# Attention over 64 units on one core: the third quarter of the next query projection goes ahead of the first head's output product

## The chip, the cores and the metric

The kernel runs on one core of a Trainium2 chip. The metric is the device time of one execution in microseconds (us), from which everything on the host is left out. Matrix products run on TensorE (PE in the rows; PEld is its load of weights, which overlaps the product before), elementwise work on VectorE (DVE), ScalarE (ACT) and GpSimd (POOL), and DMAs are issued by SyncE (SP) and ScalarE.

## What is computed

Four layers, each added to its input `x` of 8 x 128 tokens by 512: two linear layers with low-rank adapters chosen per batch, a linear layer with quantised weights, and attention with a paged cache. The attention takes nearly all the time:

```
q = rope(rmsnorm(x @ Wq.T)); k = rope(rmsnorm(x @ Wk.T)); v = x @ Wv.T     # 32 query heads, 8 key heads, D = 128
k_all = concat([k_cache[block_table], k]); v_all = concat([v_cache[block_table], v])   # 512 + 128 keys
probs = softmax(where(valid, q @ k_all.T * SCALE, -1e30))
x = x + (probs @ v_all) @ Wo.T
```

## The kernel before, in words

After a prologue of about 150 us for the first three layers, the attention is done in 64 units, one for each pair of a key head (8) and a batch (8). A unit has 4 query heads of 128 tokens, 640 keys in 5 tiles of 128, and 4 output products. Every fp32 operand is split in a high and a low part, and each product is three matmuls (`three`, L813 to L815: high x high, high x low, low x high; which of them is called low in a row depends on the side).

The units are pipelined by hand. The loop of period j on every engine works on unit j + 1 (projections `pkv` and `pq` of keys, values and queries; rotation), unit j (scores `sc` of 4 heads, mask, maximum, exponential), unit j - 1 (transposes `pt` of the probabilities, split into `ph` and `pl`, product with the values in `py`) and unit j - 2 (last value tile, split of `py` into `oh` and `ol`, output products `po` of the 4 heads, each scaled and added to `acc`). The order on each engine is written out; semaphores alone tie the engines together.

The names that the text uses:
- On TensorE: `project_kv`, `project_q(u, first, last)` (input chunks first to last of the query projection, 3 matmuls of 512 columns each, into the bank `pq`), `score(u, h)` (6 matmuls of 320 columns into `sc`; waits until the maximum of the head before has been taken, `masked`), `turn_probs(u, n)` (4 transposes into one of the two banks of `pt`; needs `pl` of tile n - 2), `attend(u, n)` (3 matmuls into `py`; needs `pl` of tile n), `output(u, h)` (3 matmuls into `po`; for h = 0 it waits for `o_lo`, that is for `ol`; for each h it waits for `added`, the sum that reads the bank before).
- On VectorE (order of one period): maximum of head 0 (L1314), `vnl`, the rotary products of the new key (L1343), their sum `kr` (L1347, both operands in SBUF), `ol`, `pl` of tile 0, maximum of head 1, `add(j-2, 0)` (L1389), `pl` of tile 1, the three rotary products of `pq` (L1328 to L1330), maximum of head 2, `add(j-2, 1)`, and so on. All the low parts have L1114, all the high parts on ScalarE L505.
- On GpSimd: `vl` (L448, values), `w_low` (L455, a chunk of the next key head's weights, in periods 2 to 57), `kl` (L442), the rotary sum of the queries (L437), and small ones.
- On ScalarE in this stretch: `vnh`, `vh`, `oh`, `ph` of tile 0, the high part of `w_half`, exponential of head 0, `ph` of tile 1, and so on.

Of the kernel before, what the change touches and what calls it, by code (L numbers as in the profile page):

```python
# [64 lines left out]
def program(nc, x_t, ids0, ids1, codebook, table, lens, w0_t, b0, a0, bm0, w1_t, b1, a1, bm1,  # L65
# [4 lines left out]
    with ExitStack() as ctx:  # L70
# [109 lines left out]
        def row_bank(b):  # L180
            return sc[:, b % 2, :] if b < B // 2 else po[:, :]
# [29 lines left out]
        def wait(eng, name, value):  # L211
            if value > 0:
                eng.wait_ge(S[name], value)

        def there(u):
            return 0 <= u < UNITS
# [594 lines left out]
        def _(pe):  # L811
            def three(bank, hi, lo, mhi, mlo, first, last):
                pe.matmul(bank, hi, mhi, start=first, stop=False)  # L813
                pe.matmul(bank, hi, mlo, start=False, stop=False)  # L814
                return pe.matmul(bank, lo, mhi, start=False, stop=last)  # L815
# [48 lines left out]
            def chunk(g, o):  # L864
                wait(pe, "xl_new", 4 * g + o - 5)
                if g == 1 and o == 0:
                    pe.wait_ge(S["x1_lo"], C)
                if g == 2 and o == 0:
                    pe.wait_ge(S["w1_lo"], C)
                if g >= 2 and o == 0:  # L870
                    pe.wait_ge(S["xl_new"], 4 * (g - 1))
                if g == 4:
                    pe.wait_ge(S["weff_lo"], o + 1)
                for c in range(C):
                    mm = base(g, o, c)
                if g >= 4:
                    mm.then_inc(S["chunk_done"], 1)
# [16 lines left out]
            def turn_rows(b):  # L894
                pe.wait_ge(S["x3_done"], 4 * (b // 4 + 1))
                if b == 0:
                    pe.wait_ge(S["xl_new"], 5 * C)
                if b == B // 2:
                    pe.wait_ge(S["xl_new"], 6 * C)
                if b % (B // 2) >= 2:  # L900
                    wait(pe, "rows_done", b - 1)
                if b > B // 2:
                    wait(pe, "rows_done", b)
                for c in range(C):
                    mm = pe.transpose(row_bank(b)[:, c * P:(c + 1) * P], acc[:, b, c * P:(c + 1) * P], ident[:, :])
                mm.then_inc(S["rows_turned"], 1)

            def project(u, bank, lo, hi, first, last):
                w = w_half[(u // B) % 2]
                for c in range(first, last):  # L910
                    cols = slice(c * (WQKV // C) + lo, c * (WQKV // C) + hi)
                    mm = three(bank, x_unit[:, u % 2, 0, c, :], x_unit[:, u % 2, 1, c, :], w[:, 0, cols], w[:, 1, cols],
                               c == 0, c == C - 1)
                return mm

            def project_kv(u):
                if there(u):
                    if u < 2:
                        pe.wait_ge(S["x_first_lo"], C)
                        pe.wait_ge(S["w0_lo"], C)  # L920
                    else:
                        pe.wait_ge(S[f"ld_xu{u % 2}"], 16 * (u // 2))
                    if u == 0:
                        pe.wait_ge(S["weff_lo"], C)
                    if u >= B and u % B == 0:
                        pe.wait_ge(S["w_lo"], u - B + 1 + WQKV // WCHUNK)
                    wait(pe, "vnew_lo", u)
                    wait(pe, "k_roped", u)
                    wait(pe, "kt_lo", u)
                    project(u, pkv[:, 0:2 * D], REP * D, (REP + 2) * D, 0, C).then_inc(S["kv_done"], 1)  # L930

            def project_q(u, first, last):
                if there(u):
                    if first == 0:
                        wait(pe, "q_lo", u)
                    mm = project(u, pq[:, :], 0, REP * D, first, last)
                    if last == C:
                        mm.then_inc(S["q_done"], 1)
# [9 lines left out]
            def turn_k(u):  # L948
                if there(u):
                    pe.wait_ge(S["k_roped"], u + 1)  # L950
                    pe.wait_ge(S["vnew_lo"], u + 1)
                    pe.transpose(turned_k, kr[:, :], ident[:, :]).then_inc(S["k_turned"], 1)

            def score(u, h):
                if there(u):
                    p = u % 2
                    if h == 0:
                        pe.wait_ge(S["q_lo"], u + 1)
                        pe.wait_ge(S["k_lo"], u + 1)
                        pe.wait_ge(S["kt_lo"], u + 1)  # L960
                        if u == 0:
                            pe.wait_ge(S["rows_done"], B // 2)
                    wait(pe, "masked", REP * u + h)
                    q = slice(h * T, (h + 1) * T)
                    for s in range(2):
                        keys = slice(s * KH, (s + 1) * KH)
                        mm = three(sc[:, s, 0:KH], qh[:, p, q], ql[:, p, q], kh[:, p, keys], kl[:, p, keys], True, True)
                    mm.then_inc(S["s_done"], 1)
# [14 lines left out]
            def attend(u, n):  # L983
                if there(u):
                    k = KT * u + n
                    if n == 0:
                        pe.wait_ge(S["v_lo"], u + 1)
                        pe.wait_ge(S["vnew_lo"], u + 1)
                        wait(pe, "o_lo", u)
                    if k == 0:  # L990
                        pe.wait_ge(S["xl_new"], 5 * C + 3)
                    pe.wait_ge(S["p_lo"], k + 1)
                    hi, lo = (vh[:, u % 2, n, :], vl[:, u % 2, n, :]) if n < CT else (vnh[:, u % 3, :], vnl[:, u % 3, :])
                    three(py[:, :], hi, lo, ph[:, k % RING, :], pl[:, k % RING, :], n == 0, n == KT - 1)\
                        .then_inc(S["attended"], 1)

            def output(u, h):
                if there(u):
                    if h == 0:
                        pe.wait_ge(S["o_lo"], u + 1)  # L1000
                        if u == 0:
                            pe.wait_ge(S["w0_lo"], len(W0_PARTS))
                            pe.wait_ge(S["rows_done"], B)
                        elif u % B == 0:
                            pe.wait_ge(S["w_lo"], u)
                    wait(pe, "added", REP * u + h)
                    q = slice(h * T, (h + 1) * T)
                    cols = slice(WQKV + h * DM, WQKV + (h + 1) * DM)
                    w = w_half[(u // B) % 2]
                    three(po[:, :], oh[:, q], ol[:, q], w[:, 0, cols], w[:, 1, cols], True, True).then_inc(S["wo_done"], 1)  # L1010
# [62 lines left out]
            for j in range(0, PERIODS):  # L1073
                project_kv(j + 1)
                if j == 0:
                    chunk(5, 2)
                score(j, 0)
                if j == 0:
                    chunk(5, 3)
                attend(j - 2, 4)  # L1080
                turn_probs(j - 1, 0)
                turn_probs(j - 1, 1)
                project_q(j + 1, 0, 2)
                score(j, 1)
                if j == 1:
                    turn_rows(4)
                output(j - 2, 0)
                project_q(j + 1, 2, 3)
                turn_probs(j - 1, 2)
                project_q(j + 1, 3, C)  # L1090
                attend(j - 1, 0)
                score(j, 2)
                turn_k(j + 1)
                if j == 1:
                    turn_rows(5)
                output(j - 2, 1)
                attend(j - 1, 1)
                turn_probs(j - 1, 3)
                score(j, 3)
                if j == 1:  # L1100
                    turn_rows(6)
                output(j - 2, 2)
                turn_q(j + 1)
                turn_probs(j - 1, 4)
                attend(j - 1, 2)
                attend(j - 1, 3)
                if j == 1:
                    turn_rows(7)
                output(j - 2, 3)
# [463 lines left out]
```

## Time and profile before

| | us |
|---|---|
| median of 3 runs | 1230.92 |
| lowest, highest | 1230.68, 1231.44 |
| profiled execution, its own time | 1231.31 |
| its span from first to last instruction | 1229.6 |

Of the profile, TensorE is busy 97% of the span, its weight loads 84%, VectorE 79%, ScalarE 68%, GpSimd 47%. A matmul's end is modelled, so the rows of matmuls touch even where TensorE has waited a little; the rows of weight loads show the waits. In the order of time, a number in brackets is the idle time of that engine ahead of the instruction, with the instruction that ended it.

### The profile page before, as it was taken

The numbers are of one execution on the slowest core, as the hardware profiler recorded it, in microseconds if no ns is written. First come the engines' busy times: TensorE is split into PE (matmuls) and PEld (weight loads), VectorE is DVE, ScalarE is ACT, GpSimd is POOL, SyncE is SP. The second block draws the span as 40 slices with busy tenths as digits, with TensorE's granted clock in tenths as the row PEclk, the third lists the DMA queues.
The fourth block names the chain that finished last, engine by engine and source line by source line (L and its number), as shares of the span: only waits on it lengthen the run. The fifth ranks groups of instructions, "written<-read, shape, count | busy, mean of one in ns | idle before, by whom it ended". The sixth has DMA issues, their size and how long they took to land.

```text
span 1229.6 us, 22271 instructions
## 1 busy us (share of the span) xinstructions
PE 1192.1 (97%) x6848; PEld 1034.5 (84%) x6848; DVE 969.8 (79%) x2011; ACT 831.8 (68%) x2257; POOL 581.5 (47%) x667
## 2 busy tenths in 40 slices
PE   6987899999999999999999999999999999999997
PEld 4766788888888888888888888888888888888885
DVE  5874478888888888888888888888888888888885
ACT  3225677777777777777777777777777776776772
POOL 5998434444444444444444444444444444443330
PEclk9998999999999999999999999999999999999998
DMA  8567888733333333333333333334333334333310
GB/s 305 204 208 233 232 266 275 226 91 88 108 108 95 104 81 99 108 104 94 98 81 108 107 98 101 84 96 108 107 92 106 77 103 108 101 87 89 84 52 26
DMA packets 209720, 151.87 MB, mean 124 GB/s; under 512 B 139833, under 2 KB 179002, under 8 KB 207554
## 3 DMA queue, kind: packets, MB, share of 16 engines
q1 hardware_dynamic: 42514, 114.52, 28.9%
q10 hardware_dynamic: 166768, 34.88, 13.7%
q8 instruction: 56, 0.92, 0.3%
q0 software_dynamic: 320, 1.05, 0.2%
q14 instruction: 62, 0.51, 0.1%
HBM read 144.11 MB, written 39.86 MB: 150 GB/s over the span
## 4 chain that ended last, share of the span: by engine, by line
PE 90%; POOL 5%; DVE 2%; ACT 1%; issue 1%; DMA 1%; ACTq 0%; DVEq 0%; POOLq 0%
PE pt L979 11%; PE sc L813 6%; PE sc L814 6%; PE sc L815 6%; PE py L813 6%; PE py L815 6%; PE py L814 6%; PE po L813 6%; PE po L815 5%; PE po L814 5%; PE pq L815 5%; PE pq L813 5%; PE pq L814 5%; PE pkv L813 2%; PE pkv L815 2%; PE pkv L814 2%
## 5 line engine op out<-in xcount | busy, mean ns | idle before, releaser
L505 ACT ACTIVATE ph<-pt 128x512 fp32r<-128x512 f32 x320 | 190.2, 595 | 117.4 <-PE py L815 83.5
L1114 DVE TENSOR_TENSOR pl<-pt,ph 128x512 fp32r<-128x512 f32 x320 | 218.7, 683 | 43.3 <-ACT ph L505 43.3
L1389 DVE SCALAR_TENSOR_TENSOR acc<-po,inv_total,acc 128x512 f32<-128x512 f32 x256 | 191.3, 747 | 7.0 <-PE po L815 6.4
L813 PE MATMUL sc<-kh,qh 128*128 128x320 f32 x512 | 163.7, 320 | 3.5 <-DVE ql L1114 2.3
L416 POOL TENSOR_SCALAR k_mean<-sums 128x1 f32<-128x1 f32 x64 | 12.2, 190 | 322.9 <-ACT squares L610 322.8
L814 PE MATMUL sc<-kl,qh 128*128 128x320 f32 x512 | 158.6, 310 | 0.0
L815 PE MATMUL sc<-kh,ql 128*128 128x320 f32 x512 | 158.1, 309 | 0.0
L1314 DVE CUSTOM_DVE_ANT_0 probs<-sc,mask_u 128x640 f32<-128x640 f32 x128 | 104.7, 818 | 60.5 <-PE sc L815 60.5
L1314 DVE CUSTOM_DVE_ANT_0 w_first<-sc,mask_u 128x640 f32<-128x640 f32 x128 | 104.8, 819 | 57.2 <-PE sc L815 57.2
L437 POOL TENSOR_TENSOR w_first<-w_first 128x512 f32<-128x512 f32 x64 | 82.8, 1294 | 81.4 <-DVE w_first L1330 81.4
L657 ACT ACTIVATE w_first<-w_first,shift,q_scale 128x640 f32<-128x640 f32 x128 | 118.2, 924 | 4.3
L657 ACT ACTIVATE probs<-probs,shift,q_scale 128x640 f32<-128x640 f32 x128 | 118.2, 923 | 4.2
L448 POOL TENSOR_TENSOR vl<-v_raw,vh 128x512 fp32r<-128x512 f32 x64 | 82.9, 1295 | 79.8 <-ACT vh L505 79.8
L813 PE MATMUL po<-w_half,oh 128*128 128x512 f32 x256 | 113.1, 442 | 5.0 <-DVE acc L1389 2.6
L813 PE MATMUL pq<-w_half,x_unit 128*128 128x512 f32 x256 | 111.9, 437 | 0.0
L442 POOL TENSOR_TENSOR kl<-k_raw,kh 128x512 fp32r<-128x512 f32 x64 | 82.8, 1294 | 60.9 <-ACT kh L505 60.9
L813 PE MATMUL py<-ph,vh 128*128 128x512 f32 x256 | 106.1, 414 | 0.0
L813 PEld LDWEIGHTS sc<-kh,qh 128*128 128x128 f32 x512 | 96.7, 189 | 9.1 <-DVE ql L1114 2.5
L815 PE MATMUL pq<-w_half,x_unit 128*128 128x512 f32 x256 | 101.9, 398 | 0.0
L814 PEld LDWEIGHTS sc<-kl,qh 128*128 128x128 f32 x512 | 96.6, 189 | 5.5
L815 PE MATMUL po<-w_half,ol 128*128 128x512 f32 x256 | 101.2, 395 | 0.0
L814 PE MATMUL po<-w_half,oh 128*128 128x512 f32 x256 | 101.1, 395 | 0.0
(258 smaller groups left out, 3331.7 us busy)
## 6 DMA issues: line engine op xcount, KB each, us to landing
kv_batch<-in_pages SPq DMA_DIRECT2D x128, 256.0 KB, 3.8
x_unit<-x_parts SPq DMA_DIRECT2D x62, 512.0 KB, 4.3
w_raw_u<-in_w_units SPq DMA_DIRECT2D x56, 320.0 KB, 4.7
k_raw<-kv_batch ACTq DMA_DIRECT2D x64, 256.0 KB, 3.5
v_raw<-kv_batch ACTq DMA_DIRECT2D x64, 256.0 KB, 2.7
mask_u<-mask_rows SPq DMA_DIRECT2D x64, 256.0 KB, 3.3
x_parts<-parts SPq DMA_DIRECT2D x6, 512.0 KB, 4.9
w_first<-in_w_units SPq DMA_DIRECT2D x1, 2560.0 KB, 9.1
```

The lines of the kernel that those rows point to most:

```text
L437: pool.tensor_tensor(qr[:, :, :], q1[:, :, :], q2[:, :, :], ALU.add).then_inc(S["q_roped"], 1)
L442: pool.tensor_tensor(kl[:, u % 2, 0:L], k_raw[:, :], kh[:, u % 2, 0:L], ALU.subtract)\
L448: pool.tensor_tensor(vl[:, u % 2, :, :], v_raw[:, :, :], vh[:, u % 2, :, :], ALU.subtract)\
L505: return act.activation(dst, src, ACT.Copy, **kw)
L657: act.activation(probs[p][:, h, :], probs[p][:, h, :], ACT.Exp, bias=shift[:, p, h:h + 1], scale=q_scale[:, p, h:h + 1], accum_out=total[: ...
L813: pe.matmul(bank, hi, mhi, start=first, stop=False)
L814: pe.matmul(bank, hi, mlo, start=False, stop=False)
L815: return pe.matmul(bank, lo, mhi, start=False, stop=last)
L979: mm = pe.transpose(pt[:, k % 2, h * T:(h + 1) * T], probs[u % 2][:, h, n * P:(n + 1) * P], ident[:, :])
L1114: return dve.tensor_tensor(dst, src, hi, ALU.subtract)
L1314: dve.tensor_tensor_reduce(out=probs[p][:, h, :].rearrange("p (s k) -> p s k", s=2), in0=sc[:, :, 0:KH], in1=mask_u[:, p, :].rearrange("p ...
L1389: dve.scalar_tensor_tensor(out=acc[:, u % B, :], in0=po[:, :], scalar=inv_total[:, u % 2, h:h + 1], in1=acc[:, u % B, :], op0=ALU.mult, op ...
```

## The change

In each period, TensorE's `project_q(j + 1, 2, 3)` is issued ahead of `output(j - 2, 0)` and no longer behind it.

```diff
                 score(j, 1)
                 if j == 1:
                     turn_rows(4)
+                project_q(j + 1, 2, 3)
                 output(j - 2, 0)
-                project_q(j + 1, 2, 3)
                 turn_probs(j - 1, 2)
                 project_q(j + 1, 3, C)
                 attend(j - 1, 0)
```

On TensorE, in period 3, between the scores of head 1 and the transposes of tile 2 (`w_half` holds the weights; waits are semaphores, `o_lo` is given by VectorE's `ol`, `added` by its sum into `acc`, `p_lo` by its `pl`):

```order
 L815 MATMUL sc<-kh,ql 128x320
+L813 MATMUL pq<-w_half,x_unit 128x512
+L814 MATMUL pq<-w_half,x_unit 128x512
+L815 MATMUL pq<-w_half,x_unit 128x512
 L813 MATMUL po<-w_half,oh 128x512 [waits added,o_lo]
 L814 MATMUL po<-w_half,oh 128x512
 L815 MATMUL po<-w_half,ol 128x512
-L813 MATMUL pq<-w_half,x_unit 128x512
-L814 MATMUL pq<-w_half,x_unit 128x512
-L815 MATMUL pq<-w_half,x_unit 128x512
 L979 MATMUL pt<-ident,probs 128x128 [waits p_lo]
```

The three products of `pq` stand ahead of the wait instead of behind the three of `po`. It is the same in the periods 2 to 62; in the periods 0 and 1 there is no `output`, from 63 on no projection.

On VectorE, at the same place in the program, from `kr` to the maximum of head 2 (`wo_done` is given by TensorE's `po`, `q_done` by the last `pq`, `s_done` by the scores):

```order
L1347 TENSOR_TENSOR kr<-k 128x128 [waits k_parts]
L1114 TENSOR_TENSOR ol<-py,oh 128x512 [waits o_hi]
L1114 TENSOR_TENSOR pl<-pt,ph 128x512 [waits p_hi]
L1314 ISA w_first,mx<-sc,mask_u 128x640 [waits s_done,shifted]
L1314 ISA mx 128x1
L1389 SCALAR_TENSOR_TENSOR acc<-po,inv_total,acc 128x512 [waits rows_done,added,wo_done,inv_done]
L1114 TENSOR_TENSOR pl<-pt,ph 128x512 [waits p_hi]
L1328 TENSOR_TENSOR w_first<-pq,tabs 128x512 [waits q_roped,q_done]
L1329 TENSOR_TENSOR w_first<-pq,tabs 128x4x64
L1330 TENSOR_TENSOR w_first<-pq,tabs 128x4x64
L1314 ISA w_first,mx<-sc,mask_u 128x640 [waits s_done,shifted]
```

Nothing moves there, nor on ScalarE, GpSimd or SyncE.

## Rows read from the trace of the kernel before

**Rows 1.** Page: busy time of each engine; granted clock of TensorE, in 40 slices
```profile
PE 1192.1 (97%) x6848; PEld 1034.5 (84%) x6848; DVE 969.8 (79%) x2011; ACT 831.8 (68%) x2257; POOL 581.5 (47%) x667
...
PEclk9998999999999999999999999999999999999998
```

**Rows 2.** Waits of weight loads, 165 to 1190: total us, times, longest us
```profile
PEld po L813 <- DVE ol L1114: 12.2, 61, 0.4
```

**Rows 3.** Order of time, TensorE, one period: start us, duration us, engine, line, operation [idle]
```profile
608.76 0.31 PE L815 MATMUL sc<-kh,ql 128*128 128x320 f32 x1
...
609.00 0.19 PEld L813 LDWEIGHTS po<-w_half,oh 128*128 128x128 f32 x1 [0.20 <-DVE ol L1114]
609.00 0.50 PE L813 MATMUL po<-w_half,oh 128*128 128x512 f32 x1
...
609.34 0.39 PE L814 MATMUL po<-w_half,oh 128*128 128x512 f32 x1
...
609.80 0.40 PE L813 MATMUL pq<-w_half,x_unit 128*128 128x512 f32 x1
...
610.49 0.60 PE L979 MATMUL pt<-ident,w_first 128*128 128x128 f32 x4
```

**Rows 4.** Order of time, TensorE, the same step behind the scores of head 3
```profile
615.86 0.31 PE L815 MATMUL sc<-kh,ql 128*128 128x320 f32 x1
...
616.24 0.39 PE L814 MATMUL po<-w_half,oh 128*128 128x512 f32 x1
616.47 0.39 PE L815 MATMUL po<-w_half,ol 128*128 128x512 f32 x1
616.70 0.60 PE L945 MATMUL pq<-ident,w_first 128*128 128x128 f32 x4
```

**Rows 5.** Order of time, weight loads: the first and the last of the 61
```profile
170.22 0.19 PEld L813 LDWEIGHTS po<-w_half,oh 128*128 128x128 f32 x1 [0.22 <-DVE ol L1114]
...
1182.88 0.19 PEld L813 LDWEIGHTS po<-w_half,oh 128*128 128x128 f32 x1 [0.41 <-DVE ol L1114]
```

**Rows 6.** Order of time, what leads to ol in that period
```profile
606.03 0.28 ACT L505 ACTIVATE vnh<-pkv 128x128 fp32r<-128x128 f32 x1 [1.26 <-PE py L815]
...
606.90 1.30 POOL L448 TENSOR_TENSOR vl<-v_raw,vh 128x512 fp32r<-128x512 f32 x1 [1.21 <-ACT vh L505]
...
607.30 1.04 DVE L1347 TENSOR_TENSOR kr<-k 128x128 f32<-128x128 f32 x1
...
608.27 0.68 DVE L1114 TENSOR_TENSOR ol<-py,oh 128x512 fp32r<-128x512 f32 x1
...
608.50 1.57 POOL L455 TENSOR_TENSOR w_half<-w_raw_u,w_half 128x640 fp32r<-128x640 f32 x1 [0.30 <-ACT w_half L505]
```

**Rows 7.** The instructions of kr's line: ns least/median/most, first and last start us
```profile
L1347 DVE TENSOR_TENSOR kr<-k x64: 291/1039/1256, 119.8 to 1181.0; 128x128 f32<-128x128 f32 x64
```

**Rows 8.** Order of time, VectorE behind ol in that period
```profile
608.87 0.67 DVE L1114 TENSOR_TENSOR pl<-pt,ph 128x512 fp32r<-128x512 f32 x1
...
610.21 0.74 DVE L1389 SCALAR_TENSOR_TENSOR acc<-po,inv_total,acc 128x512 f32<-128x512 f32 x1
610.87 0.68 DVE L1114 TENSOR_TENSOR pl<-pt,ph 128x512 fp32r<-128x512 f32 x1
611.83 0.69 DVE L1328 TENSOR_TENSOR w_first<-pq,tabs 128x512 f32<-128x512 f32 x1 [0.28 <-PE pq L815]
...
613.51 0.82 DVE L1314 CUSTOM_DVE_ANT_0 probs<-sc,mask_u 128x640 f32<-128x640 f32 x1 [0.33 <-PE sc L815]
```

**Rows 9.** Order of time, TensorE, what VectorE's results must be ready for
```profile
610.26 0.59 PEld L979 LDWEIGHTS pt<-ident,w_first 128*128 128x128 f32 x4
...
613.05 0.31 PE L815 MATMUL sc<-kh,ql 128*128 128x320 f32 x1
...
615.02 0.19 PEld L813 LDWEIGHTS sc<-kh,qh 128*128 128x128 f32 x1
```

**Rows 10.** Waits of all engines, 165 to 1190: GpSimd for ScalarE's half of w_half
```profile
POOL w_half L455 <- ACT w_half L505: 17.1, 56, 0.3
```

## The prediction

> **What bounds the kernel now.** I read the page first. TensorE is busy 97% of the span, no other engine over 79%, and its granted clock shows a 9 (90% or more) in the slices 5 to 39, so the upper of its two levels, 2.4 GHz [rows 1]. That share hides short waits, since the ends of matmuls are modelled: between 165 and 1190 us the matmul rows show no wait at all, while the weight loads in front of them do. So the second view is that of waits, of the weight loads alone, in that stretch. It has a single row: `po` waits for `ol` on VectorE, 61 times, 12.2 us in all, 0.4 at most [rows 2]. The reader is to see two things: the count is exactly the number of periods from j = 2 to j = 62, and nothing else makes TensorE wait there. VectorE, ScalarE and GpSimd all have idle time that ends on a result of TensorE or of one another. TensorE sets the period.
>
> The third view is the order of time in one period. The last score product of head 1 starts at 608.76, `po` at 609.00 and its second product at 609.34: 0.58 us over two steps, with 0.20 idle before the weight load [rows 3]. The same pair of steps behind the scores of head 3, where nothing has to be waited for, takes 616.24 - 615.86 = 0.38 us [rows 4]. So the wait costs 0.58 - 0.38 = 0.20 us of real time, the same as the idle time of the weight load; none of it is an artefact of the record. It stands at 0.22 in the first period and 0.41 in the last, 1012.66 us later, so one period takes 1012.66 / 60 = 16.88 us [rows 5].
>
> Why `ol` is late: after `attend(j-2, 4)` ScalarE copies `vnh` (606.03) and then `vh`, GpSimd takes 1.30 us for `vl` up to 608.20, and VectorE's sum `kr`, which starts at 607.30, ends at 608.34, right behind it. `ol` runs from 608.27 to 608.95, and the load of `po` starts at 609.00 [rows 6]. `kr` takes 1.04 us in the median where its shortest takes 0.29 [rows 7]: it stands still while GpSimd works.
>
> **The change, part by part.** It adds and removes nothing: 3 matmuls of `pq` and 3 of `po` change places in each period in which both exist, that is j = 2 to 62. No DMA, no other queue moves, and no instruction of another engine is put elsewhere.
>
> *The wait that goes.* The three `pq` products take 610.49 - 609.80 = 0.69 us [rows 3]. They need `x_unit` and `w_half` alone, which the first half of the same projection has already used, so they follow the scores without a wait. They start at 608.76 + 0.15 = 608.91 (0.15 being the step from a score to the next product, 0.38 less one step of 0.23, which is a third of the 0.69), the third at 609.37. A weight load starts together with the product ahead of it, so `po` would be asked for at 609.37, and `ol` is there for a load at 609.00. Spare time: 0.37 us. The chain to `ol` starts with TensorE's own `attend(j-2, 4)`, and nothing between that and the place is touched, so this spare time does not shrink as periods get shorter. Even the 0.4 us wait, the longest, is 0.2 more than the usual and fits. Saved: all of the 61 waits, 12.2 us.
>
> *The neighbours.* Score to `pq` replaces score to `po`, and `po` to `pt` transposes replaces `pq` to `pt`. Both are products of 512 columns: `po` to transposes takes 616.70 - 616.47 = 0.23 us [rows 4]; `pq` to transposes takes 610.49 - 610.26 = 0.23, as the load of `pt` at 610.26 starts together with the last `pq` product [rows 3, 9]. Cost 0.
>
> *The new wait, on VectorE.* `add(j-2, 0)` starts at 610.21, straight after the maximum of head 1. Now the third `po` product starts at 609.37 + 3 x 0.23 = 610.06 and lasts 0.39, so `add` starts at about 610.50: VectorE is 0.29 us later. Queued behind it are `pl` of tile 1 (610.87), the three rotary products of `pq` and the maximum of head 2 [rows 8]. The rotary products waited 0.28 us for `pq`. This wait ends 0.2 us earlier now, and VectorE is there at 611.83 - 0.28 + 0.29 = 611.84, so they start where they do now. The maximum of head 2 waits 0.33 us for the scores [rows 8], which come 0.20 us earlier: 0.13 us of that wait is left. There VectorE has caught up.
>
> *Who waits for that.* `output(j-2, 1)` needs the `add`, which ends near 611.24. `attend(j-1, 1)` and the transposes of tile 3 need `pl` of tile 1, ready near 610.87 + 0.29 + 0.69 = 611.85. All of these stand behind the last score of head 2, which starts at 613.05, in future 612.85 [rows 9]: a whole microsecond spare. The next thing that TensorE could be kept by is the score of head 3: it needs the maximum of head 2, done at 613.51 + 0.82 = 614.33 and asked for at 615.02, 0.69 us later [rows 8, 9]. Since this maximum starts on TensorE's own scores, the 0.69 stay. The transposes of tile 2 need `pl` of tile 0, done at 608.87 + 0.67 = 609.54, and their load starts at 610.26, now 610.06: 0.5 us spare [rows 8, 9]. Cost of this part: 0, with 0.13 us of idle time left in front of the maximum and 0.69 behind it. If that cover were gone, each tenth of a microsecond that VectorE comes too late would cost 61 x 0.1 = 6.1 us.
>
> *Before and after.* Ahead of j = 2 there is no `output`, after j = 62 no projection, so the orders are the same there. The waits of the last three periods stay.
>
> **Sum.** The profiled execution took 1231.31 us, with a span of 1229.6 and 1.7 us around it. 1231.31 - 12.2 = 1219.1. The median of the three runs is 0.39 lower, 1230.92, so the forecast is **1218.7 us**; the period goes from 16.88 to 16.68. The size of the wait is bounded by the two ways to read it, idle time (12.2) and steps (61 x 0.19 to 0.20 plus 0.4, also about 12), and the three runs of before lie within 0.8 us.
>
> **The rivals.**
>
> *Part of it comes back (10%).* VectorE's lateness of 0.29 + 0.20 = 0.49 us relative to TensorE meets 0.28 + 0.33 = 0.61 us of idle time, which is only just more. Should the operations behind `add` need longer than I put them, because they follow one another through semaphores now instead of waiting together for TensorE, the excess must still pass 0.69 us before a score waits. For it speaks how little is left in front of the maximum; against it the 0.69. A wait of half the old size, 0.1 us, would give 1231 - 6 = 1225; this case covers 1221 to 1228.
>
> *No change (5%).* The 0.20 us might belong to the step from scores to `po`, not to `ol`. Against it speaks head 3, where the same step has none [rows 4]. Or a loop that does not run through TensorE has a period of 16.88 us too; against that, every engine's idle time ends on TensorE's results. It would give 1230.9.
>
> *Slower (3%).* `kr` loses to GpSimd once more. Now GpSimd pauses 0.30 us between `vl` and `w_low`, waiting for ScalarE's half of `w_half` [rows 6], in all 56 periods that have a `w_low` [rows 10], and `kr` ends in this pause. If `w_low` (1.57 us) came first, `kr` would end near 608.20 + 1.57 + 0.14 = 609.91, `ol` near 610.52 and `po` would load at 610.57 instead of 609.37: a wait of 1.20 in place of 0.20, 56 x 1.0 = 56 us, so 1287. It decides from the point where the half of `w_half` is ready 0.30 us earlier against `vl`. Both come from ScalarE's same queue behind `vh`, and nothing in that queue ahead of them depends on what moves, hence so small a chance.
>
> The Trainium skill, page "SBUF — State Buffer", section "Who interferes with whom", says that a VectorE instruction with two SBUF inputs and a GpSimd instruction that reads SBUF exclude each other for the whole instruction, whichever is issued second waiting. By that rule `kr` would lose to `w_low` as told, if it were second. The trace agrees with the rule as far as it shows it: 1.04 us against 0.29, with the end just behind that of `vl` [rows 6, 7]. By the rule, too, none of the operations which move in time on VectorE can be held up so, as each of them reads PSUM for one input.
>
> **How the numbers follow.** Full gain 82%, part of it 10%, none 5%, slower 3%. The first covers 1217.6 to 1220. To leave out less than 2 in 10 the range takes in a small part of the second: 1217.4 to 1222.5. Faster or slower by over 0.2% means by 2.5 us, about what can be told from no change: faster 0.92, same 0.05, slower 0.03.
>
> **What would show it.** Right: the row of `po` waiting for `ol` is gone between 165 and 1190 us; period 16.68; `add(j-2, 0)` waits about 0.2 to 0.3 us for `po`; the wait of the rotary products for `pq` is near 0, that of the maximum of head 2 near 0.1. Wrong: a weight load of `sc`, `pt`, `py` or `po` that waits for VectorE in each period, or a `kr` longer than 1.3 us.

## The result and the profile after

| | us |
|---|---|
| changed kernel, median of 6 runs | 1218.88 (1217.44 to 1220.17) |
| kernel before, median of 6 runs on the same chip | 1230.85 (1230.51 to 1232.24) |
| ratio | 0.990, 95% interval 0.989 to 0.9911 |
| profiled execution of the changed kernel, its span | 1218.89, 1217.2 |

The kernel is 12.0 us faster, 1%. The forecast was 1218.7.

The page of the changed kernel, to be held against [rows 1]: TensorE is busy for 12.3 us less, with the same instructions, as the waits had been counted as busy time of the products around them. The other engines do what they did.

```profile
PE 1179.8 (97%) x6848; PEld 1034.2 (85%) x6848; DVE 968.9 (80%) x2011; ACT 830.0 (68%) x2257; POOL 583.2 (48%) x667
```

The waits of the weight loads between 165 and 1180 us, where [rows 2] had 61 waits of `po` for `ol` (total us, times, longest us):

```profile
PEld pt L979 <- ACT w_first L657: 0.8, 1, 0.8
```

All 61 are gone. (The waits for `ol` of the last units, ahead of which no projection stands, are still there from 1180 us on, 3.1 us in all as before.) In their place stands a single wait, once in the stretch, which I had not expected; the period that holds it took 236.84 - 219.59 = 17.25 us, 0.57 more than the others. The period, from the first to the last load of `po` of head 0 [rows 5]:

```profile
169.52 0.19 PEld L813 LDWEIGHTS po<-w_half,oh 128*128 128x128 f32 x1
...
1170.91 0.19 PEld L813 LDWEIGHTS po<-w_half,oh 128*128 128x128 f32 x1
```

That is 1170.91 - 169.52 = 1001.39 us for 60 periods, 16.69 each with the one wait in it, against 16.88. Without it, it is (1001.39 - 0.57) / 60 = 16.68.

One period in the order of time, TensorE, at the place of [rows 3] (start us, duration us, engine, line, operation):

```profile
603.18 0.31 PE L815 MATMUL sc<-kh,ql 128*128 128x320 f32 x1
...
603.33 0.39 PE L813 MATMUL pq<-w_half,x_unit 128*128 128x512 f32 x1
...
603.80 0.19 PEld L813 LDWEIGHTS po<-w_half,oh 128*128 128x128 f32 x1
...
604.02 0.40 PE L813 MATMUL po<-w_half,oh 128*128 128x512 f32 x1
...
604.72 0.60 PE L979 MATMUL pt<-ident,w_first 128*128 128x128 f32 x4
```

The reader sees `pq` follow the scores at 0.15 us, the load of `po` start at 603.80 with nothing in brackets, and the distance from the last score to the first transpose fall from 610.49 - 608.76 = 1.73 to 604.72 - 603.18 = 1.54 us.

VectorE in the same period, as in [rows 6, 7, 8] (number in brackets: idle before, and what ended it; "issue" stands where no releaser is inferred):

```profile
601.72 1.05 DVE L1347 TENSOR_TENSOR kr<-k 128x128 f32<-128x128 f32 x1
602.69 0.68 DVE L1114 TENSOR_TENSOR ol<-py,oh 128x512 fp32r<-128x512 f32 x1
603.29 0.67 DVE L1114 TENSOR_TENSOR pl<-pt,ph 128x512 fp32r<-128x512 f32 x1
...
604.98 0.75 DVE L1389 SCALAR_TENSOR_TENSOR acc<-po,inv_total,acc 128x512 f32<-128x512 f32 x1 [0.27 <-issue]
605.64 0.68 DVE L1114 TENSOR_TENSOR pl<-pt,ph 128x512 fp32r<-128x512 f32 x1
606.24 0.68 DVE L1328 TENSOR_TENSOR w_first<-pq,tabs 128x512 f32<-128x512 f32 x1
...
607.74 0.82 DVE L1314 CUSTOM_DVE_ANT_0 probs<-sc,mask_u 128x640 f32<-128x640 f32 x1 [0.15 <-PE sc L815]
```

`ol` is over at 603.37 and was asked for at 603.80. The new wait of the sum into `acc` for `po` is there, 0.27 us; the wait of the rotary products for `pq` is gone; that of the maximum of head 2 has fallen from 0.33 to 0.15.

**Where the rest lies.** Between the two profiled executions the time fell by 1231.31 - 1218.89 = 12.4 us. The last score product of head 1 stands ahead of all that moved, and so marks the place. In period 2 it starts at 169.95 before and at 168.91 after: 1.0 us come from the prologue, which the change does not touch. From there to the same product in period 63 it takes 1196.69 - 169.95 = 1026.74 us before and 1184.15 - 168.91 = 1015.24 after, 11.5 less: 12.1 by the waits that went, and 0.57 back by the new single wait. From there to the end it takes 0.1 us more than before. In the prologue TensorE's granted clock was 0.97 before and 1.00 after in the stretch 120 to 170 us (busy us of the engines, granted clock, share of the DMA engines, GB/s; first before, then after):

```profile
120.00:170.00 50.00, 44.62 (x261) 39.01 (x259) 24.86 (x61) 34.16 (x96) 18.40 (x25) 0.97 0.86 252
```

```profile
120.00:170.00 50.00, 44.63 (x270) 39.12 (x269) 26.07 (x63) 35.13 (x98) 19.46 (x25) 1.00 0.87 255
```

The change moves nothing there, and e9, with the new order too, had 0.97 again, so this 1.0 us is scatter.

### The profile page after: what moved, and what is told of

The parts are those of the page before. It is cut to its first block, busy times and chain, and to the rows that moved or that the text cites. A ratio compares the mean times of both kernels' runs of the same rounds, so it can differ in the third digit from the quotient of the medians.

```text
span 1217.2 us, 22271 instructions
## 1 busy us (share of the span) xinstructions
PE 1179.8 (97%) x6848; PEld 1034.2 (85%) x6848; DVE 968.9 (80%) x2011; ACT 830.0 (68%) x2257; POOL 583.2 (48%) x667
## 4 chain that ended last, share of the span: by engine, by line
PE 91%; POOL 5%; ACT 1%; DVE 1%; issue 1%; ACTq 0%; DVEq 0%; POOLq 0%
PE pt L979 11%; PE sc L813 6%; PE sc L814 6%; PE sc L815 6%; PE py L813 6%; PE py L815 6%; PE py L814 6%; PE po L813 5%; PE po L815 5%; PE po L814 5%; PE pq L815 5%; PE pq L813 5%; PE pq L814 5%; PE pkv L813 3%; PE pkv L815 3%; PE pkv L814 3%
## 5 line engine op out<-in xcount | busy, mean ns | idle before, releaser
L416 POOL TENSOR_SCALAR k_mean<-sums 128x1 f32<-128x1 f32 x64 | 12.2, 191 | 322.5 <-ACT squares L610 322.4
L813 PE MATMUL po<-w_half,oh 128*128 128x512 f32 x256 | 107.0, 418 | 4.7 <-DVE acc L1389 2.6
L814 PE MATMUL po<-w_half,oh 128*128 128x512 f32 x256 | 101.2, 395 | 0.0
```

## The experiments

Each kernel was compared with the kernel before on its chip, whose median was 1231.26 us beside e1 to e7 and e10, 1230.49 beside e8 and e9, 1231.58 beside e11 and e12. The runs of one kernel spread over 0.5 to 5 us, so differences below 2 us in a median are not read here; the rows decide them. What a wait costs per period is read from the first and the last of the 61 loads of `po` of head 0, as in [rows 5]. The difference of the medians divided by 61 is more than that, as it holds the prologue and the last units too.

### e1: old order, ol ahead of kr on VectorE

```diff
                 rope_k(j + 1)
                 o_low(j - 2)
+                rope_k_sum(j + 1)
```

(`rope_k` loses its last step, the sum `kr`, to the new `rope_k_sum`.)

> Old order on TensorE; on VectorE the sum kr is issued behind ol instead of ahead of it. Theory (the wait is for ol, and ol is late because kr stands still until GpSimd's vl ends): ol no longer has kr ahead of it and ends near 608.0 instead of 608.95 in the time of the profile of before, the 0.20 us wait of po goes, so does 12 us: 1218.5 to 1219.5, without any change on TensorE. Rival (the 0.20 us belong to the step from scores to po, whatever comes before): 1230.9, with the wait still in the rows. Rival (kr, now second, loses to w_low as well): kr over 2 us long, but with turn_k far behind it the time stays near 1218.7.

Measured: 1218.85 us, ratio 0.9892 (0.9875 to 0.9908), period 16.68. There is no wait of a weight load at all between 165 and 1180 us, although TensorE's order is that of before. So the 0.20 us did belong to `ol`, not to the step from scores to `po`. In the order of time (VectorE, then GpSimd's `vl`), and the line of `kr` (ns least, median, most):

```profile
601.62 0.73 DVE L1343 SCALAR_TENSOR_TENSOR k<-pkv,k_rstd,tabs 128x128 f32<-128x128 f32 x3
602.42 0.69 DVE L1114 TENSOR_TENSOR ol<-py,oh 128x512 fp32r<-128x512 f32 x1
603.03 0.40 DVE L1350 TENSOR_TENSOR kr<-k 128x128 f32<-128x128 f32 x1
603.35 0.68 DVE L1114 TENSOR_TENSOR pl<-pt,ph 128x512 fp32r<-128x512 f32 x1
```

```profile
601.98 1.30 POOL L448 TENSOR_TENSOR vl<-v_raw,vh 128x512 fp32r<-128x512 f32 x1 [1.21 <-ACT vh L505]
```

```profile
L1350 DVE TENSOR_TENSOR kr<-k x64: 291/398/402, 120.0 to 1170.4; 128x128 f32<-128x128 f32 x64
```

`ol` starts at 602.42, in the midst of GpSimd's `vl` (601.98 to 603.28), and is not held up. `kr` starts at 603.03 and takes 0.40 instead of 1.04 us [rows 7]: it stands still only until `vl` is over. None of it goes to `w_low`. This is what held `ol`: an instruction ahead of it in the queue that GpSimd blocked.

### e2: new order, ol ahead of kr

```diff
                 rope_k(j + 1)
                 o_low(j - 2)
+                rope_k_sum(j + 1)
```

> New order on TensorE together with ol ahead of kr on VectorE. Theory (TensorE waits for nothing more in a period, so that a second cure of the same wait brings nothing): 1218.9, period 16.68. Rival (ol was still felt in another way, or VectorE's order matters elsewhere): faster than 1217 or slower than 1221.

Measured: 1218.29 us, ratio 0.9889 (0.9872 to 0.9905). The two cures do not add up; one wait can be removed once. TensorE's list in the steady stretch again has one single wait:

```profile
PEld pt L979 <- ACT w_first L657: 0.4, 1, 0.4
```

### e3: the output product one step further down

```diff
                 project_q(j + 1, 2, 3)
-                output(j - 2, 0)
                 turn_probs(j - 1, 2)
+                output(j - 2, 0)
                 project_q(j + 1, 3, C)
```

> The output product of head 0 goes one step further down, behind the transposes of tile 2. VectorE's add then starts about 0.42 us later than in the changed kernel; the maximum of head 2 starts about 0.28 us after its scores are there, and ends about 0.4 us before TensorE asks for it. Theory (the cover is what I worked out: VectorE may be late until the score of head 3 asks): 1218.9, no wait of a weight load, and the wait of the maximum of head 2 for the scores gone. Rival (the cover was only the idle time of 0.13 us in front of that maximum): 0.28 us x 61, so near 1236.

Measured: 1224.82 us, ratio 0.9939 (0.9922 to 0.9955), 6 us slower than the changed kernel. A miss, and the rows say why (waits of the weight loads; then VectorE in one period):

```profile
PEld pt L979 <- DVE pl L1114: 16.7, 61, 0.5
```

```profile
605.53 0.68 DVE L1114 TENSOR_TENSOR pl<-pt,ph 128x512 fp32r<-128x512 f32 x1
...
607.71 0.75 DVE L1389 SCALAR_TENSOR_TENSOR acc<-po,inv_total,acc 128x512 f32<-128x512 f32 x1 [0.76 <-issue]
...
610.23 0.82 DVE L1314 CUSTOM_DVE_ANT_0 probs<-sc,mask_u 128x640 f32<-128x640 f32 x1
```

```profile
606.26 0.42 PEld L979 LDWEIGHTS pt<-ident,w_first 128*128 128x128 f32 x4 [0.27 <-DVE pl L1114]
```

I had followed the instruction that moved down, and not the one that it moved up: the transposes of tile 2 now come 0.69 us earlier and wait for `pl` of tile 0 (605.53 to 606.21), 61 times 0.27 us. Each of them costs much less than that: the 60 periods take 1176.31 - 171.31 = 1005.00 us, 16.75 each, most of them 16.74, so 0.06 us more than in the changed kernel, or 3.6 of the 6 us. The last units are 2 us longer, and the prologue of the profiled execution is 1.2 us longer by scatter. The score of head 3 does not wait, although VectorE is later: the sum starts after 0.76 us of waiting, and the maximum of head 2 has no idle time left in front of it. That part of the expectation held.

### e10: the same, with ol ahead of kr

> The output product behind the transposes of tile 2, as in e3, together with ol ahead of kr on VectorE. With kr behind ol, pl of tile 0 comes 0.6 us earlier, so the transposes need not wait for it; VectorE's add is still later by about 0.42 us than in the changed kernel. Theory (e3 lost its 6 us by the transposes asking 0.69 us earlier for pl, and nothing by VectorE being late behind add): 1218 to 1219. Rival (the lateness behind add has a price of its own): 1224.

Measured: 1220.54 us (1218.8 to 1220.95), ratio 0.9914 (0.9897 to 0.9931). The median is between the two expectations, closer to the first, and nearer than 2 us to both the changed kernel and e2. The waits decide it: in the steady stretch there is again only one, at the one place where e2 and the changed kernel have theirs, none of the transposes for `pl`, none of a score for a maximum; while VectorE's sum waits up to 0.9 us in each period:

```profile
PEld pt L979 <- ACT w_first L657: 0.5, 1, 0.5
```

```profile
DVE acc L1392 <- issue: 57.7, 61, 0.9
```

Its profiled execution has a span of 1217.0 us, the changed kernel 1217.2. Its 60 periods take 1171.70 - 171.81 = 999.89 us, 16.66 each. So VectorE's lateness behind the sum costs nothing yet, and against this kernel, which has the same order on TensorE, the waits of e3 cost 0.08 us of the period.

### e4: the output product behind the last quarter

```diff
                 project_q(j + 1, 2, 3)
-                output(j - 2, 0)
                 turn_probs(j - 1, 2)
                 project_q(j + 1, 3, C)
+                output(j - 2, 0)
                 attend(j - 1, 0)
```

> The output product of head 0 goes behind the last quarter of the projection. VectorE's add waits until about 1.1 us later than in the changed kernel, the maximum of head 2 ends about 0.3 to 0.35 us after the score of head 3 asks for it. Theory: a new wait of sc for the maximum in each period, 61 x 0.3 to 0.35, so 1237 to 1240, slower than before although ol waits for nobody. Rival (VectorE catches up elsewhere): 1218.9.

Measured: 1240.17 us, ratio 1.0065 (1.0049 to 1.0082), 21 us slower than the changed kernel and 9 slower than the one before, though `ol` is waited for nowhere:

```profile
PEld pt L979 <- DVE pl L1114: 16.7, 60, 0.5
PEld sc L813 <- DVE mx L1314: 14.1, 60, 0.2
```

```profile
614.85 0.76 DVE L1389 SCALAR_TENSOR_TENSOR acc<-po,inv_total,acc 128x512 f32<-128x512 f32 x1 [1.45 <-issue]
...
617.37 0.82 DVE L1314 CUSTOM_DVE_ANT_0 probs<-sc,mask_u 128x640 f32<-128x640 f32 x1
```

Both parts are in the list: the wait of e3, and the score of head 3 that waits for the maximum of head 2, 14.1 / 60 = 0.24 us. The 60 periods take 1192.11 - 171.58 = 1020.53 us, 17.01 each, most of them 17.00: 0.32 more than in the changed kernel, of which 0.06 to 0.08 are the part of e3 and about 0.25 the score. I had put the score's wait alone at 0.30 to 0.35, a little too much. Here VectorE's lateness has its price, from the point that the prediction named.

### e5 and e6: ol later by 0.3 us, in the old and in the new order

```diff
+                    low(ol[:, 0:128], py[:, 0:128], oh[:, 0:128]).then_inc(S["o_pad"], 1)
+                    dve.wait_ge(S["o_pad"], u + 1)
                     low(ol[:, :], py[:, :], oh[:, :]).then_inc(S["o_lo"], 1)
```

> Old order, and ahead of ol a copy of its first 128 columns is made, so that ol comes about 0.32 us later (128 columns take 0.28 on VectorE here, and a semaphore follows). Theory (TensorE stands exactly as long as ol is late): the wait of po goes from 0.20 to 0.52 us, 61 x 0.32 = 19.5 us more, so near 1250. Rival (the 0.20 us are a fixed cost of the step and ol was there in time): 1231.

> New order with the same 0.32 us of delay of ol. Theory (0.37 us to spare in front of po): all of it disappears in the spare time, 1218.9, up to 1222 if the delay is a little over 0.37. Rival (the exchange removed the wait but left no room): 1238.

Measured: 1252.55 us in the old order, ratio 1.0172 (1.0155 to 1.0189), 21.3 us more than before, with a period of (1203.10 - 170.47) / 60 = 17.21 us, 0.33 more; 1220.13 us in the new one, ratio 0.9909 (0.9888 to 0.993), 1.3 us more than the changed kernel and inside the spread, with the period still at 16.69. From the start of `kr` to the end of `ol` it takes 1.97 us in both (median), 0.33 more than before. The same delay costs 21 us at one place, all of what it is, and at most 1 at the other. The waits for `ol` in both (e5, then e6):

```profile
PEld po L813 <- DVE ol L1114: 31.1, 59, 0.7
```

```profile
PEld po L813 <- DVE ol L1114: 0.4, 2, 0.2
```

### e7: ol later by one whole low part, in the new order

The same edit with 512 columns in place of 128.

> New order with a delay of ol by one whole low part and its semaphore, 0.68 + 0.04 = 0.72 us. Theory: the spare 0.37 us are used up and 0.35 us are waited in each of 61 periods, 21 us, so near 1240. With the transposes of tile 2 asking for a delayed pl as well it may be a little more. Rival (more room than 0.37): 1219 to 1230.

Measured: 1235.67 us, ratio 1.004 (1.0024 to 1.0055), 16.8 us more than the changed kernel. Per period it is 0.22 us, where 0.35 had been expected: the first and the last of the loads are

```profile
170.85 0.19 PEld L813 LDWEIGHTS po<-w_half,oh 128*128 128x128 f32 x1 [0.41 <-DVE ol L1114]
...
1185.39 0.19 PEld L813 LDWEIGHTS po<-w_half,oh 128*128 128x128 f32 x1 [0.61 <-DVE ol L1114]
```

so 1185.39 - 170.85 = 1014.54 us, 16.91 each, most of them 16.90. The other 3.6 us lie in the last units, where `ol` has no cover, and in the prologue of the profiled execution (1.0, scatter). The waits, and one period:

```profile
PEld po L813 <- DVE ol L1114: 24.0, 60, 0.6
```

```profile
607.84 1.04 DVE L1347 TENSOR_TENSOR kr<-k 128x128 f32<-128x128 f32 x1
608.80 1.40 DVE L1114 TENSOR_TENSOR ol<-py,oh 128x512 fp32r<-128x512 f32 x2
...
610.26 0.19 PEld L813 LDWEIGHTS po<-w_half,oh 128*128 128x128 f32 x1 [0.40 <-DVE ol L1114]
```

From the start of `kr` to the end of `ol` it takes 610.20 - 607.84 = 2.36 us, and 603.37 - 601.72 = 1.65 in the changed kernel: a delay of 0.71. The last `pq` product starts at 609.91, and the load that would have started with it comes at 610.26, 0.35 us later. So 0.36 us of the delay went into the spare time, as forecast. What was wrong is the price: of the 0.35 us only 0.22 are lost. The loads count 24.0 / 60 = 0.40 us of idle time each.

### e8: cache pages issued earlier

```diff
-        PAGES_BY = [4 * NPP, 76, 80, 92, 104, 116, B * NPP]
+        PAGES_BY = [4 * NPP, 77, 84, 96, 108, 120, B * NPP]
```

> The changed kernel with the cache pages issued a little earlier: counts by period 77, 84, 96, 108, 120, 128 in place of 76, 80, 92, 104, 116, 128, so that the last 12 pages of the batch that the load of k_raw waits for near 229 us are not issued in the very period before it. Theory (the single wait of the transposes for the exponential, 0.8 us, comes from ScalarE standing at that load until the pages are there): ScalarE's wait of 2.6 us for kv_batch is under 1.0, the one wait goes, 0.5 us faster at most, 1218.3. Rival (the DMA engines are the limit, not the time of issue): no difference, or x_unit and mask come later and something else waits.

Measured: 1220.75 us (1217.93 to 1223.05), ratio 0.992 (0.9905 to 0.9934). What was aimed at was ScalarE's wait for the pages in the changed kernel (second row of the first fence); in e8 it is gone, and ScalarE waits for the weight chunks in its place (second fence):

```profile
ACT kh L505 <- DMA k_raw<-kv_batch: 4.5, 2, 2.3
ACT shift L505 <- DMA kv_batch<-in_pages: 2.6, 1, 2.6
```

```profile
ACT w_half L505 <- DMA w_raw_u<-in_w_units: 6.5, 4, 2.2
```

The pages stand ahead of the weight chunks in SyncE's queue. TensorE's one wait for the exponential is gone too, but others take its place (waits of the weight loads in the same stretch):

```profile
PEld po L813 <- DVE acc L1389: 0.8, 2, 0.5
PEld pq L945 <- POOL w_first L437: 0.6, 1, 0.6
PEld sc L813 <- DVE mx L1314: 0.6, 2, 0.4
```

No gain; whether it is a small loss, the spread of the medians does not tell. By the loads of `po`, periods 3 and 4 took 17.23 and 17.64 us in place of 16.68, 1.5 us lost in this execution, against 0.57 in the changed kernel's. The rival has the better of it: a transfer brought forward pushes another one back.

### e9 and e11: two banks for the last unit, with and without the pages; e12: the changed kernel again

```diff
+        def out_bank(u, h):
+            return pq[:, :] if spare(u) and h % 2 else po[:, :]
...
-                    wait(pe, "added", REP * u + h)
+                    wait(pe, "added", REP * u + h - (1 if spare(u) and h > 0 else 0))
```

(`output` writes and `add` reads `out_bank(u, h)`; `spare(u)` is u == UNITS - 1.)

> As e8, and in the last unit the output products of heads 1 and 3 go to the bank pq, which is free by then, so that they need not wait until VectorE's sum has read po. Theory (the three waits of po for acc behind head 0 of the last unit, 1.3 to 1.6 us each, become shorter, the sums following one another at 0.67 us): 2 to 3 us less than e8, so about 1216. Rival (VectorE's sums are themselves the limit at the end): less than 1 us.

> The changed kernel with the second bank in the last unit alone, pages as they were. Theory (e9 owed its gain to the end of the kernel, where the waits for acc fell from 4.7 to 1.6 us, and nothing to the pages): 3 us less than the changed kernel in the same call. Rival (the pages did it): no difference to e12, and e9 stays alone at 1215.7.

> The changed kernel once more, beside e11 on the same chip: 1218.9, within 1217.4 to 1220.2, the span of its six runs. Theory and rival agree here; it is the base for e11, and shows how far e8 (1220.75) lies from it.

Measured: e9 1215.7 us, ratio 0.9878 (0.9864 to 0.9892). e11 1215.16 us, ratio 0.9867 (0.9852 to 0.9882), beside e12 with 1218.52 us, ratio 0.9896 (0.9882 to 0.9909). So e11 is 3.4 us faster than the changed kernel beside it, without the earlier pages; e9 is 3.2 below the changed kernel's 1218.88 and 5 below e8, of which the rows at the end explain 3. The waits at the end, from 1180 us on, e12 and then e11 (the line numbers of e11 are six higher):

```profile
PEld po L813 <- DVE acc L1389: 4.1, 4, 1.3
```

```profile
PEld po L819 <- DVE acc L1395: 0.5, 2, 0.3
PEld pq L819 <- DVE acc L1395: 0.3, 1, 0.3
```

4.1 us have become 0.8. How long the end takes depends on TensorE's clock as well. From the first output product of the last unit to the end of the last sum it takes 1214.33 - 1207.11 = 7.2 us in e12 and 1211.92 - 1207.45 = 4.5 in e9, both with products of 0.39 us there, so the second bank gives 2.8 us. In the profiled execution of the changed kernel the same stretch takes 9.1 us: between these products TensorE idles 0.8 to 1.4 us, and from 1210 us on its granted clock is 0.50, the lower of its two levels, 1.2 GHz, and products of the same shape take 0.63 us. In e11 (granted clock 0.66 from 1205 to 1210 us) it takes 5.6. e11 is the fastest kernel of this study, 16.4 us or 1.3% below the one before.

## Where the prediction was right and where not, point by point

**What bounds the kernel.** Confirmed from both sides. Taking the wait away by TensorE's order (the change) or by VectorE's (e1) gives the same 12 us, both together (e2) no more. Making `ol` later in the old order costs what it is later (e5).

**The size of the wait.** 0.20 us by two readings, 61 times, 12.2; the rows give 12.1 saved, 0.19 to 0.20 in the period, and 0.57 lost again by a wait that the sum did not have. That the medians, 12.0 us apart, meet the forecast within 0.2 us is therefore in part luck: the runs of the changed kernel alone spread over 2.7 us.

**The neighbours cost nothing.** Right: the steps are 0.15 and 0.23 us as before.

**The new wait of the sum.** Forecast 0.2 to 0.3 us, found 0.27; the sum starts 604.98 - 603.18 = 1.80 us after the last score of head 1, and 610.21 - 608.76 = 1.45 before, so VectorE is 0.35 us later there, forecast 0.29; the wait of the rotary products is gone; the maximum of head 2 waits 0.15, forecast 0.13.

**Spare time.** The 0.37 us in front of `po` were right: `ol` ends at 603.37, a load could follow 0.05 us later (as 609.00 follows 608.95 in [rows 3, 6]), and the load started at 603.80, so 0.38; e7 gives 0.36. Wrong was what I took a load's lateness beyond it to cost, all of it in the expectation of e7: 0.35 us late cost 0.22. The spare time of the transposes of tile 2 had been put at 0.5 us: asked for 0.69 us earlier in e3, their load came at 606.26 and the last `pq` product started at 606.03, so it was 0.23 us late and 0.46 had been spare. That of the score of head 3 ran out in e4 within 0.1 us of where the 0.69 put it.

**The rivals.** "Part of it comes back" did not happen in the steady stretch; e4 shows that the mechanism is real, and e10 that it has not set in with a sum that waits 0.9 us, three times the 0.27. "No change" is refuted by e1. "Slower", where `kr` would lose to `w_low`: it did not happen in the changed kernel (longest `kr` 1.25 us), nor in e1, where `kr` started even later; it was not forced, so its price of 56 us stays an estimate. The rule of the Trainium skill, page "SBUF — State Buffer", section "Who interferes with whom", is borne out further by e1: `ol`, which reads PSUM for one input, ran at 0.69 us through `vl`, and `kr`, with two inputs in SBUF, waited for the end of `vl` (0.40 us in the median, 0.29 at the shortest).

**What was missed.** The prediction put down nothing for a wait that shorter periods might bring up. With shorter periods the page loads, which are issued by period but take their own time, fell behind once: ScalarE stood 2.62 us at a load of `k_raw` in period 5, where it had stood 0.99 before, and TensorE waited 0.8 us for the exponential. It cost 0.57 of the 12.1 us. The pages came at the same time in both (the next instruction starts at 231.77 and 231.91), but ScalarE was there at 229.15 in place of 230.92. Of these 1.77 us the four waits that were gone by then make 0.8; the rest is the prologue's scatter. It is not a fixed price. In e1, with the same period, it did not come up. In e12, the same kernel again, ScalarE stands there for only 0.8 us, but 3.42 us a little before, until an earlier `k_raw` has landed; GpSimd gets its input later by that, TensorE waits 0.98 us for GpSimd (last row below), and period 5 takes 17.81 us, 1.13 more than the others. The rows are of the changed kernel, of the kernel before and of e12:

```profile
231.77 0.30 ACT L505 ACTIVATE shift<-mx,q_neg 128x1 f32<-128x1 f32 x1 [2.62 <-DMA kv_batch<-in_pages]
```

```profile
231.91 0.29 ACT L505 ACTIVATE shift<-mx,q_neg 128x1 f32<-128x1 f32 x1 [0.99 <-DMA kv_batch<-in_pages]
```

```profile
224.68 0.63 ACT L505 ACTIVATE kh<-k_raw 128x512 fp32r<-128x512 f32 x1 [3.42 <-DMA k_raw<-kv_batch]
...
228.34 0.42 PEld L945 LDWEIGHTS pq<-ident,w_first 128*128 128x128 f32 x4 [0.98 <-POOL w_first L437]
```

## What to carry to other kernels

A constant small wait of the busiest engine's weight loads, at one place and in every period, was worth its sum in full here, where something independent could be issued ahead of it; look for it in the waits of the loads, not of the products. Before moving an instruction, work out the spare time of both that change places: of the one that goes down, who reads its result, and of the one that comes up, what it needs (e3). And ask what stands ahead of the late operand in its own queue: a change of two lines on VectorE did the same here.

## What the runs showed of the hardware

The idle time in front of a weight load is not always what is lost. Behind a score of 320 columns, 0.20 us idle cost 0.19 to 0.20 us of the period, and 0.33 us more idle cost 0.33 more (e5); behind `pq` products of 512 columns, 0.40 us idle in front of `po` cost 0.22 (e7), and 0.27 us idle in front of the transposes cost 0.06 to 0.08 (e3, against the changed kernel and e10). A product that waits behind its load starts together with it (609.00 and 609.00 in [rows 3]), while otherwise it starts 0.15 to 0.23 us after it. So part of the wait was lead that the load had, not loss; this explanation is argued from the rows, and was not tested by itself.

The time of a product follows the granted clock: 0.39 us for 512 columns at 1.00 (e12), 0.63 at 0.50 (the changed kernel from 1210 us on).
